# Decoder block: context keys' input and values prepared in the linear stage, masked exponentials replaced on VectorE, a new order of the softmax attention

**Profile.** How to read it: one execution, slowest core, us unless ns; L and a number is a source line. 1 busy time by engine, 2 the same in 40 slices (tenths; PEclk the granted TensorE clock), 3 DMA queues, 4 the chain that set the end, 5 groups by cost and what they waited for, 6 DMA issues and landing times. The chain is left out here.

```text
span 1025.4 us, 22889 instructions
## 1 busy us (share of the span) xinstructions
PE 871.5 (85%) x7649; PEld 649.9 (63%) x7650; DVE 556.6 (54%) x1409; ACT 393.2 (38%) x1108; POOL 287.2 (28%) x454
## 2 busy tenths in 40 slices
PE   4888856999999734999999499999995599999985
PEld 2444424777777633999999367777773366666663
DVE  3999973555555532343433255545541467777753
ACT  1444431445444410212121033434332367776752
POOL 1666641111110342000000222111202454444321
PEclk9999975999999756999999799999998899999986
DMA  5796003000000011111112400000000000000000
GB/s 173 269 377 206 15 21 103 10 14 8 12 8 2 1 42 62 37 36 36 36 36 67 144 17 12 17 10 10 5 1 16 5 13 9 19 20 18 14 12 31
DMA packets 37873, 49.78 MB, mean 49 GB/s; under 512 B 4852, under 2 KB 32404, under 8 KB 37688
## 3 DMA queue, kind: packets, MB, share of 16 engines
q1 hardware_dynamic: 34312, 40.07, 11.8%
q0 software_dynamic: 2640, 7.21, 2.1%
q10 hardware_dynamic: 864, 1.76, 0.5%
HBM read 36.68 MB, written 12.33 MB: 48 GB/s over the span
## 5 line engine op out<-in xcount | busy, mean ns | idle before, releaser
L782 DVE TENSOR_REDUCE a_smax<-a_p_s 128x4 f32<-128x512 f32 x128 | 82.0, 683 | 53.5 <-PE a_p_s L900 53.5
L790 DVE TENSOR_SCALAR a_q_t<-a_p_q,constants,a_q_bias 128x128 f32<-128x128 f32 x128 | 43.8, 405 | 99.8 <-PE a_p_q L854 99.8
L715 ACT ACTIVATE a_prob<-a_p_s 128x512 f32<-128x512 f32 x128 | 66.1, 602 | 68.6 <-PE a_p_s L961 68.6
L1290 PEld LDWEIGHTS e_p_h<-e_xs_t,e_w_now 128*128 128x128 f32 x736 | 87.3, 195 | 2.0 <-issue 0.9
L1290 PE MATMUL e_p_h<-e_xs_t,e_w_now 128*128 128x128 f32 x736 | 87.5, 278 | 0.5 <-issue 0.5
L1276 PE MATMUL e_p_y<-w,e_hidden_t 128*128 x368 | 83.2, 379 | 0.0
L170 POOL TENSOR_SCALAR a_rstd<-a_mv 128x1 f32<-128x1 f32 x32 | 6.1, 189 | 250.9 <-DVE a_mv L805 250.9
L1276 PEld LDWEIGHTS e_p_y<-w,e_hidden_t 128*128 128x128 f32 x368 | 68.1, 190 | 8.6
L1212 ACT ACTIVATE e_hidden_t<-e_p_h,e_b_now 128x128 f32<-128x128 f32 x92 | 26.3, 369 | 112.1 <-PE e_p_h L1290 112.1
L1228 DVE TENSOR_SCALAR e_hidden_t<-e_p_h,e_b_now 128x128 f32<-128x128 f32 x92 | 25.9, 344 | 73.7 <-PE e_p_h L1290 73.7
L525 PE MATMUL l_p_q<-l_wq,l_xn_t 128*128 128x512 f32 x128 | 61.4, 603 | 0.0
(11 more groups left out here) (263 smaller groups left out, 2010.3 us busy)
## 6 DMA issues: line engine op xcount, KB each, us to landing
w<-in_w_w SPq DMA_DIRECT2D x16, 1024.0 KB, 13.0
tokens_by_expert<-l_zero SPq DMA_DIRECT2D x23, 128.0 KB, 3.3
e_xs<-tokens_by_expert SPq DMA_DIRECT2D x23, 128.0 KB, 2.0
experts_output<-e_y POOLq DMA_DIRECT2D x23, 128.0 KB, 2.0
x<-in_x_seq SPq DMA_DIRECT2D x4, 512.0 KB, 5.2
x_by_sequence<-x SPq DMA_DIRECT2D x16, 128.0 KB, 1.7
x<-x_by_sequence SPq DMA_DIRECT2D x4, 512.0 KB, 6.3
out<-p_result SPq DMA_DIRECT2D x16, 128.0 KB, 1.7
```

The costliest lines, as they stand in the source:

```text
L715: nc.scalar.activation(prob[:, i, :], p_s[i][:], ACT.Exp).then_inc(exp_ready, 1)
L782: nc.vector.tensor_reduce(smax[:, i, 0:4], halves(p_s[i][:]), AX.X, ALU.max).then_inc(max_ready, 1)
L790: t = nc.vector.tensor_scalar(q_t[:, half, parity], p_q[:, half * P:(half + 1) * P], k.const("parity")[:, parity:parity + 1], q_bias[:, ha ...
L1290: t = nc.tensor.matmul(o, w1_now[:, s, i, j * P:(j + 1) * P], xs_t[:, i, :], start=i == 0, stop=i == KD - 1)
```

**Old kernel.**

| | us |
|---|---|
| median of 3 runs | 1030.05 |
| lowest and highest | 1028.65, 1032.26 |
| the profiled execution | 1027.1 |
| its span | 1025.4 |
| TensorE busy | 871.5 |
| VectorE busy | 556.6 |
| ScalarE busy | 393.2 |
| GpSimd busy | 287.2 |

**Task.**

```python
x = x + linear_attention(layernorm(x))        # layer norm of keys and values, causal sum
# second: cross attention, 16 heads of 16
q, k, v = heads(xn @ Wq + bq), heads(context @ Wk + bk), heads(context @ Wv + bv)
x = x + softmax(q @ k.T / 4) @ v @ Wo + bo
x = x + experts(layernorm(x))                 # top 1 of 8
# fourth: self attention, 16 heads of 16
mask = (diff >= 0) & (diff < 64)              # diff = query position - key position
scores = where(mask, q @ k.T / 4, -inf)
x = x + softmax(scores) @ v @ Wout.T + bout
x = x + perceiver_attention(ctx, layernorm(x), mask)
x = x + routed_ffn(layernorm(x))
```

**Modification.** Three things are done. The context tile's transposes and the value projection move from layer 0 to the linear stage, which stores the transposed context and the values (with their column of ones) to device memory; layer 0 loads them. In layer 1 the turned scores get no mask: VectorE takes the minimum of the exponentials and a table that holds 1e30 where a key is allowed and 0 elsewhere. In both attention layers the order of each engine's step is new, queries, keys and values have two buffers, the pipeline has a depth of 5 instead of 3, the sum with the experts' output moves from VectorE to GpSimd, and the first load of x in layer 0 is one tile instead of four.

```diff
+    put("cap", np.where((col >= row) & (col - row < WINDOW), -FAR, 0.0))
...
-    put16("window_t", np.where((col >= row) & (col - row < WINDOW), 0.0, FAR))
...
                 if st.has(1):
-                    n = st.n(1)
+                    n, s = st.n(1), st.slot(1)
                     act.wait_ge(xt_ready, n + 1)
                     after(act, kv_ready, n - 1)
-                    nc.scalar.copy(xn_t[:, st.slot(1), :], p_xt[:, 0:D]).then_inc(xt_copied, 1)
+                    nc.scalar.copy(xn_t[:, s, :], p_xt[:, 0:D])
+                    after(act, kept[s], 32 * st.use(1))
+                    nc.scalar.copy(ctx_t[:, s, 0, :], p_xt[:, D:D + P])
+                    nc.scalar.copy(ctx_t[0:C - P, s, 1, :], p_xt[0:C - P, D + P:2 * D]).then_inc(xt_copied, 1)
+                    if not isinstance(st.pair, int) or n + 2 <= N:
+                        act.dma_start(token[:, s, :], k.ctx_tok[bass.ds(n + 2, 1)].rearrange("a s c -> (a s) c")
+                                      ).then_inc(token_loaded[s], 16)
...
+                if st.has(1):
+                    n, s = st.n(1), st.slot(1)
+                    act.wait_ge(values_ready, n + 1)
+                    nc.scalar.copy(values[:, s, :, 0:HD], p_xt[:, 0:D].rearrange("p (h c) -> p h c", c=HD)).then_inc(
+                        values_copied, 1)
+                    act.wait_ge(values_copied, n + 1)
+                    act.nop(nofuse=True)
+                    act.dma_start(k.ctx_t_dram[bass.ds(n, 1)].rearrange("a p c d -> (a p) c d"), ctx_t[:, s]).then_inc(
+                        kept[s], 16)
+                    act.dma_start(k.values_dram[bass.ds(n, 1)].rearrange("a p h c -> (a p) h c"), values[:, s]
+                                  ).then_inc(kept[s], 16)
...
                 if st.has(1):
                     n, s = st.n(1), st.slot(1)
                     pe.wait_ge(xn_ready, n + 1)
-                    after(pe, xt_copied, n)
+                    pe.wait_ge(token_loaded[s], 16 * (st.use(1) + 1))
+                    after(pe, values_copied, n)
                     for c in range(KD):
-                        t = nc.tensor.transpose(p_xt[:, c * P:(c + 1) * P], xn[:, s, c * P:(c + 1) * P],
-                                                k.const("ident"))
-                    t.then_inc(xt_ready, 1)
+                        nc.tensor.transpose(p_xt[:, c * P:(c + 1) * P], xn[:, s, c * P:(c + 1) * P],
+                                            k.const("ident"))
+                    nc.tensor.transpose(p_xt[:, D:D + P], token[:, s, 0:P], k.const("ident"))
+                    nc.tensor.transpose(p_xt[0:C - P, D + P:2 * D], token[:, s, P:C], k.const("ident")).then_inc(
+                        xt_ready, 1)
...
                 if st.has(1):
                     n, s = st.n(1), st.slot(1)
+                    if st.starts(1):
+                        pe.wait_ge(xv_loaded, 32)
+                    for i, rows in enumerate((P, C - P)):
+                        t = nc.tensor.matmul(p_xt[:, 0:D], ctx_t[0:rows, s, i, :], k.wa[0:rows, 2, i, :], start=i == 0,
+                                             stop=i == KD - 1)
+                    t.then_inc(values_ready, 1)
...
+        def cap_masked(i):
+            return nc.vector.tensor_tensor(halves(prob[:, i, :]), halves(prob[:, i, :]),
+                                           k.const("cap").unsqueeze(1).to_broadcast([P, 4, P]), ALU.min)
...
+                for a, b, loaded in ((0, 1, x_head), (1, 4, x_second), (4, 8, x_loaded), (8, 12, x_loaded),
+                                     (12, 16, x_loaded)):
+                    sp.dma_start(k.x[:, a:b, :], k.x1_dram.rearrange("(s n) d -> s n d", n=N)[:, a:b, :]
+                                 ).then_inc(loaded, 16)
+                    if a == 1:
                         for slot in range(2):
-                            sp.dma_start(token[:, slot, :], k.ctx_tok[slot]).then_inc(token_loaded[slot], 16)
+                            sp.dma_start(ctx_t[:, slot], k.ctx_t_dram[slot]).then_inc(ctx_loaded[slot], 16)
...
+                if st.has(0) and (not isinstance(st.pair, int) or st.pair > 0):
                     n, s = st.n(0), st.slot(0)
...
+                    sp.wait_ge(k_ready, n - 1)
+                    sp.dma_start(ctx_t[:, s], k.ctx_t_dram[bass.ds(n, 1)].rearrange("a p c d -> (a p) c d")).then_inc(
+                        ctx_loaded[s], 16)
+                if st.has(2):
+                    n, s = st.n(2), st.slot(2)
+                    after(sp, pv_ready, n - 1)
+                    sp.dma_start(v1[:, s], k.values_dram[bass.ds(n, 1)].rearrange("a p h c -> (a p) h c")).then_inc(
+                        values_loaded[s], 16)
...
+            for step in range(N + 1):
+                if step < N:
+                    n = step
+                    if not cross and n + 1 < N:
+                        after(pool, x_summed, n)
+                        gather(n + 1, (n + 1) % 2)
+                    if not cross:
+                        pool.wait_ge(moe_loaded[n % 2], 16 * (n // 2 + 1))
+                        nc.gpsimd.tensor_tensor(row(k.x, n), moe[:, n % 2, :], row(k.x, n), ALU.add).then_inc(x_summed, 1)
...
+                if 1 <= step <= N:
+                    n = step - 1
+                    pool.wait_ge(xn_ready, n + 1)
+                    pool.wait_ge(row_bias_ready, 1)
+                    nc.gpsimd.tensor_tensor(row(k.x, n), row(k.x, n), row_bias[:], ALU.add).then_inc(x_biased, 1)
...
+                if not cross and st.has(4):
+                    n = st.n(4)
+                    for i in range(STRIPS):
+                        dve.wait_ge(exp_ready, STRIPS * n + i + 1)
+                        cap_masked(i).then_inc(prob_masked, 1)
                 if st.has(3):
-                    n = st.n(3)
+                    for i in range(STRIPS):
...
+                if st.has(2):
+                    n, s = st.n(2), st.slot(2)
+                    dve.wait_ge(q_ready, n + 1)
+                    after(dve, st_ready, STRIPS * (n - 1))
+                    for half in range(2):
...
+            pipeline(dve, N, 5, work)
...
+                if st.has(5):
+                    n = st.n(5)
                     pe.wait_ge(att_t_copied, n + 1)
                     o = p_pv[:, 0:D]
                     for i in range(KD):
                         t = nc.tensor.matmul(o, att_t[:, i, :], wo[:, i, :], start=i == 0, stop=i == KD - 1)
                     t.then_inc(o_ready, 1)
                 if st.has(2):
+                    n, s = st.n(2), st.slot(2)
+                    if cross:
+                        pe.wait_ge(ctx_loaded[s], 16 * (st.use(2) + 1))
+                    else:
+                        pe.wait_ge(in_copied, n + 1)
+                        after(pe, v_copied, n)
+                    after(pe, k_copied, n)
+                    after(pe, m_copied, n - 1)
...
+                    t.then_inc(k_ready, 1)
+                if st.has(3):
+                    n, s = st.n(3), st.slot(3)
+                    after(pe, exp_ready, STRIPS * n)
+                    pe.wait_ge(q_copied, n + 1)
+                    pe.wait_ge(k_copied, n + 1)
+                    pe.nop(nofuse=True)
+                    if not cross:
+                        for i in range(STRIPS):
+                            nc.tensor.matmul(halves(p_s[i][:]), k.const16("ident"), k.const16("window").unsqueeze(
+                                1).to_broadcast([P, 4, P]), start=True, stop=False, skip_group_check=True)
...
+                            if j == 3:
+                                t.then_inc(s_ready, 1)
+                if st.has(2):
                     n = st.n(2)
+                    pe.wait_ge(in_copied, n + 1)
+                    after(pe, q_copied, n)
...
+                    t.then_inc(q_ready, 1)
+                    if not cross:
+                        pe.wait_ge(k_copied, n + 1)
...
+                        t.then_inc(v_ready, 1)
+                if st.has(4):
+                    n, s = st.n(4), st.slot(4)
+                    if cross:
+                        pe.wait_ge(values_loaded[s], 16 * (st.use(4) + 1))
+                    else:
+                        pe.wait_ge(v_copied, n + 1)
+                    after(pe, x_ready, n)
+                    for i in range(STRIPS):
+                        hold(pe, exp_ready if cross else prob_masked, STRIPS * n + i + 1)
...
+                    t.then_inc(pv_ready, 1)
+                if st.has(1):
+                    n, s = st.n(1), st.slot(1)
+                    pe.wait_ge(xn_ready, n + 1)
+                    after(pe, in_copied, n)
+                    if st.has(5):
+                        pe.wait_ge(att_t_copied, st.n(5) + 1)
...
+                    t.then_inc(in_ready, 1)
+                if st.has(4):
+                    n = st.n(4)
+                    pe.wait_ge(pvt_copied, n + 1)
...
+                    t.then_inc(turned_back, 1)
+                if st.has(3):
+                    n = st.n(3)
```

(129 more changed lines are left out.)

194 lines of the change are left out of this document (69 added, 125 removed).

**Predicted.** TensorE was taken to bound both attention layers and VectorE the linear stage, whose pace would change over to TensorE. The terms 19 + 10 - 10 - 3 gave 16 us saved, hence 1014 us, range 996 to 1031.

**After the run.** The kernel now needs 1.2% more time.

The kernel after takes 1041.01 us (median of 4 runs, 1038.31 to 1043.68), the kernel before 1029.35 us beside it: 11.7 us slower, ratio 1.0117 with a 95% interval of 1.0071 to 1.0162. The forecast was 1014 us. The profiled execution took 1043.68 us, its span 1042.0 us.

A forecast was written before the change was run, and what follows sets the result against it.

The forecast's parts named there:

- TensorE sets the pace of both attention layers, VectorE that of the linear stage: Before the change: TensorE busy 20.95 of 21.00 us in layer 0, 22.48 of 23.00 in layer 1; VectorE 9.75 of 10.00.
- Layer 0 saves 1.2 us a tile, 19 us: Layer 0: loses the 1.22 us value projection and about 0.5 of transposes, gets back some 0.5 of exposed copy.
- The exposed copy: Both attention layers: the 0.59 us copy between probability-value product and transposes back is exposed, costing some 0.5 us.
- Layer 1 saves 0.6 us a tile, 10 us: Layer 1: loses 1.03 us of mask matmuls, has the exposed copy, may wait 0.2 us for exponentials.
- freed small waits: Layer 1: small waits set free by the change give a little back; no separate size given.
- VectorE can bear the four masking passes: Layer 1: VectorE gains four passes of 0.61 us, 2.5 us a tile, bearable with 12.28 of 23.00 busy.
- The linear stage loses 0.6 us a tile, 10 us: Linear stage: TensorE gains 1.7 us a tile, more than its 1.3 us slack, and becomes the pace-setter.
- Two more pipeline steps cost 5 us in all, the smaller load returns 2: Attention layers: two more steps a layer cost about 5 us filling and draining; the smaller first x load returns 2.
- The strongest way to the other side: Linear stage loses 24 us through ScalarE, VectorE's masking eats layer 1's gain: near 1036 us; chance of slower 0.14.

**Why the prediction was wrong.**

The kernel got 11.7 us slower (1029.35 to 1041.01 us) where 16 us of gain, 1014 us, had been forecast. The main cause: work was moved by where an engine had room, and what it cost or saved depended on where it stood among the waits. Three places in the new program cost time. The value product of the context, 1.22 us on TensorE, stands in the linear stage (the first, a linear attention) between the transposes of q and k and the gram product for which VectorE waits; it alone accounts for 14.2 of the 16.8 us that the stage lost (with it left out the stage took 162.2 us instead of 176.4). And in both attention layers the new order leaves ScalarE's copy between the product with the values and the transposes back without cover; when other work was put over it, the kernel took 1020.6 us instead of 1041.0, faster than the kernel before (1031.0 beside it). And the first result of layer 1 comes 8.7 us later behind the layer's start, 2.1 us of it by GpSimd's sum and the rest not isolated. So the change pays 10 us once the copy is covered, with the loss in the linear stage still in it; as built it loses 12.

Step by step:

- **TensorE sets the pace of both attention layers, VectorE that of the linear stage.** Right for before. What it doesn't say is how much of TensorE's busy time merely fills a wait. In layer 0 TensorE was busy 20.95 of 21 us, yet taking the context's value projection and transposes out of each tile in the old order, 1.56 us by their starts (225.83 to 226.99 and 227.48 to 227.88), shortened a tile by 0.13 us, from 10.41 to 10.28 on average. With the context work gone, the new order then gave 11.2 us over the layer (183.1 to 171.9); what it gives without that move was not run.
- **Layer 0 saves 1.2 us a tile, 19 us.** The direction was right, the size off: 0.63 us a tile, 13.9 us over the layer. The work taken out was 1.56 us where 1.72 had been reckoned (the 0.5 us for the two transposes was an estimate; 0.40 by their starts). The exposed copy was priced at 0.5 us and cost 0.56. The term put at nothing was the new neighbours: four pieces of work (the turned scores, the product that takes the largest off them, the transposes of the result, the query projection) each hold TensorE 0.09 to 0.12 us longer, from their start to the next one's, than in the old order, 0.4 us in all. Covering the copy gave 0.72 us, so some of that went with it.
- **Layer 1 saves 0.6 us a tile, 10 us.** Wrong, and the largest miss: the tile grew from 11.48 and 11.56 in turn to 11.70 us, and the layer by 8.0. The terms named then, 1.03 us for the masks less 0.5 for the copy less 0.2 for a wait, leave 0.3 us; the other 0.3 was put down to freed small waits without a row. The term for the masks was nearly right (1.03 us forecast, 0.86 measured by putting them back, 13.3 us over the layer). The step that failed was to give layer 1 the same exposed copy, 0.5 us, as layer 0. Here the copy of the values waits until this step's product is done, since its buffer is the one that the product of two tiles earlier read, and it stands in ScalarE's queue ahead of the copy that TensorE wants: the copy costs TensorE 0.89 us (1.11 us from the start of the input's transposes to the transposes back, 0.22 once it was covered). The last exponential ahead of the masks costs 0.35 us more (the key projection's start to the next is 1.33 us, 702.48 to 703.81, and was 0.98, 704.19 to 705.17). Against that a wait of 0.24 us ahead of the output projection is gone. Seen without the replaced masks, the rest of the change cost a tile 1.0 us (12.56 against 11.52 on average) and layer 1 21.3 us (202.9 to 224.2).
- **VectorE can bear the four masking passes.** Right. The four passes over the exponentials take 3.0 us a tile, not 2.5, and VectorE is busy 17.7 of 24 us, but the product with the values starts without a wait behind them, and with these masks on TensorE again, and no such passes, the kernel got slower, not faster (1052.8 us).
- **The linear stage loses 0.6 us a tile, 10 us.** Right in direction; it lost 1.0 us a tile, 16.8 us. I reckoned with TensorE's slack and ScalarE's longer copy, as if the product could lie anywhere. It lies in a loop between TensorE and VectorE, so 1.0 of its 1.2 us was added. One place earlier, where TensorE was idle 0.63 us, the stage took 5.6 us less in one run.
- **Two more pipeline steps cost 5 us in all, the smaller load returns 2.** Layer 0 fills as fast as before (26.8 us to its first x written, 27.9 before). In layer 1 the first x came 8.7 us later (36.7 us against 28.0 behind the row bias, the layer's start). With its sum back on VectorE instead of GpSimd it was 34.6 us, and covering the copy left it at 37.4, so this is a cost beside the copy's; most of it stays open. It was put at some 5 us for all layers and is larger for layer 1 alone. Between first and last x written layer 1 is 0.7 us shorter (170.4 against 171.1): the longer tiles are made up for by the last two steps, 9.79 and 8.49 us where they took 11.54 and 9.97, so its loss shows up as filling.
- **The strongest way to the other side** was put as 24 us in the linear stage and no gain in layer 1, near 1036 us (its terms add up to 1038), through ScalarE and VectorE's masking chain. That its time was near was luck; neither mechanism did it. With ScalarE's copies and transfers kept and the product gone, the linear tile was back at 7.86 us, and with the masks back on TensorE layer 1 got slower, not faster (224.2 us against 210.9).

The Trainium skill, "Perfetto Trace Analysis", section "Optimization Strategy", says to look for gaps between the slices of the engine in question and for the semaphore that ends each. This case's trace agrees where gaps exist: those ahead of the transposes back, 0.34 us in layer 0 and 0.68 in layer 1, led to 20.4 us. The waits that the moved context work had covered were no gaps before; they opened, to 0.81 to 0.90 and 0.24 us a tile, when it left.

**What to carry to other kernels.**

Before taking work off a saturated engine, ask what the engine waits for if that work is not there: list the producer and the consumer on other engines on each side of it, and put something else over each round trip. Before adding work to an engine with room, find the loop it will stand in; here it cost about half as much ahead of a wait (0.5 us a tile) as inside the loop (1.0 of its 1.2 us). On an in-order engine that serves two consumers, as ScalarE here, issue first the copy that the pacing engine needs next.

**What the runs showed of the hardware.**

VectorE's masking pass and GpSimd slow each other. In layer 1 of the kernel after, the 64 passes have a mean of 797 ns, a median of 685 and single ones up to 1667 ns; the 16 that had no GpSimd instruction beside them averaged 684 ns, the 37 that shared more than half a microsecond with one 884. GpSimd's small power operation ran 0.892 us at the median, against 0.561 us with the masks on TensorE, as these lines for the kernel after and then the one with the masks back show (minimum, median, maximum in ns):

```profile
L172 POOL TENSOR_TENSOR a_rstd<-a_rstd,constants x13: 555/892/909, 602.6 to 739.6; 128x1 f32<-128x1 f32 x13
```

```profile
L173 POOL TENSOR_TENSOR a_rstd<-a_rstd,constants x13: 551/561/577, 602.7 to 751.3; 128x1 f32<-128x1 f32 x13
```

The Trainium skill, "SBUF — State Buffer", section "SBUF: two separate sides", says that a VectorE operation with two SBUF inputs and a GpSimd operation that reads SBUF take turns on a shared port pair. The trace agrees in kind: both of the pass's inputs lie in SBUF, and both operations took longer together. What this costs the kernel was not isolated; in both layers' steady tiles TensorE was the engine that set the pace.
